# First attention stage written out in one slot order, with second buffers for key words and input and output tiles in every second slot

## The edit

Class `Softmax`, class `LayerNorm` and `over_batches` go, and their code moves into the stage. All engines now run one list of slots, 0 to 133, written out in full, without a loop: slot n takes the scores of head n (of 128), the transposes of head n - 3, and so on, across the batches. The input `xT`, the key words `kh` and `kl` and the latent values `latv` have two buffers by turns of batches. `yT` has 12 places for pairs in place of 8. The input tokens are loaded straight into `X`; sums and layer norm are done there, and the buffers `xtok` and `res` go. The four output tiles of a batch go to slots 20, 22, 24 and 26 counted from the batch's first slot, and VectorE takes each sum at the head of the slot that follows; the four tiles of the last batch have a bank each. The values are projected into `ps_kv` in place of `ps_y`, in the batch's slot 2 in place of 4, and the keys' latent of the next batch in slot 12 in place of 14.

```diff
-def over_batches(slot, eng, lag, ahead=1):
-    def batch(b):
-        for h in range(lag, H):
-            slot(b, h)
-        for h in range(lag):
-            if h < 2:
-                slot(b, H + h)
-            slot(b + 1, h)
-            if h >= 2:
-                slot(b, H + h)
-    for h in range(lag):
-        slot(0, h)
-    with eng.Fori(0, B - ahead) as b:
-        batch(b)
...
-        xT = S.sb("xT", [P, KT, L])
+        xT = [S.sb(f"xT{j}", [P, KT, L]) for j in range(2)]
...
+        kh = [S.sb(f"kh{j}", [P, L], R32) for j in range(2)]
+        kl = [S.sb(f"kl{j}", [P, L], R32) for j in range(2)]
+        latv = [S.sb(f"latv{j}", [P, TT, LD]) for j in range(2)]
...
-        NEXT, VALUES, OUT = H - 2, 4, {H + 4: (0, 1), H + 5: (2, 3)}
+        START, KEYS, VALUES, KEEP_VALUES, OUT, ADD, WRITE = 12, 13, 2, 3, (20, 22, 24, 26), (21, 23, 25, 27), 28
+        LOAD_X, LOAD_TOKENS = 2, 4
+        LAST_OUT, LAST_ADD = NHEAD0 + 4, NHEAD0 + 5
+        SLOTS_ALL = range(LAST_ADD + 1)
...
+            def _(pe):
...
+                latent(0)
+                project(0)
+                for n in SLOTS_ALL:
+                    if n < NHEAD0:
+                        scores(n)
+                    if 0 <= n - BACK0 < NHEAD0:
+                        transposes(n - BACK0, (0, 1))
+                    if batch_at(n, START) is not None and batch_at(n, START) + 1 < B:
+                        latent(batch_at(n, START) + 1)
+                    if pair_ahead(n) is not None:
+                        project(pair_ahead(n))
+                    if pair_behind(n) is not None:
+                        attend(pair_behind(n))
+                    if batch_at(n, VALUES) is not None:
+                        values(batch_at(n, VALUES))
+                    if 0 <= n - BACK0 < NHEAD0:
+                        transposes(n - BACK0, (2,))
+                    for b, t in out_tiles(n, OUT, LAST_OUT):
                         out(b, t)
...
+            def _(dve):
...
+                def add(b, t):
+                    if t == 0:
+                        dve.wait_ge(s_xtok, 16 * (b + 1))
+                        if b >= 1:
+                            dve.wait_ge(s_x, TT * b)
+                    dve.wait_ge(s_out, TT * b + t + 1)
+                    at = X[:, b * TT + t, :]
+                    dve.tensor_tensor(at, out_bank(b, t)[:, 0:D], at, ALU.add).then_inc(s_sum, 1)
+                    dve.wait_ge(s_sum, TT * b + t + 1)
+                    dve.bn_stats(stats[:, t, :], at).then_inc(s_stat, 1)
+                    dve.wait_ge(s_stat, TT * b + t + 1)
+                    dve.bn_aggr(mv[:, t, :], stats[:, t, :]).then_inc(s_mv, 1)
...
+                for n in SLOTS_ALL:
+                    for b, t in out_tiles(n, ADD, LAST_ADD):
+                        add(b, t)
+                    if n < NHEAD0:
+                        mask_max(n)
+                    if 0 <= n - BACK0 < NHEAD0:
+                        copy_turned(n - BACK0, 1)
+                    if 0 <= n - 2 < NHEAD0:
+                        normalise(n - 2)
+                    if pair_ahead(n) is not None:
+                        q_low(pair_ahead(n))
```

More of the change, by code:

```diff
@@ L72, in sem @@
         return self.sems[-1]
-def start_at_one(eng, *sems):
-    for s in sems:
-        eng.sem_inc(s, 1)
 def due(value):
     return not isinstance(value, int) or value > 0
[L86 to L209, removed]
@@ L212, in over_batches @@
-def over_batches(slot, eng, lag, ahead=1):
-    def batch(b):
-        for h in range(lag, H):
-            slot(b, h)
-        for h in range(lag):
-            if h < 2:
-                slot(b, H + h)
-            slot(b + 1, h)
-            if h >= 2:
-                slot(b, H + h)
-    for h in range(lag):
-        slot(0, h)
-    with eng.Fori(0, B - ahead) as b:
-        batch(b)
[L231 to L234, removed]
+BACK0 = 3
@@ L237, in layer0_attention @@
+NHEAD0 = B * H
+NPAIR0 = NHEAD0 // 2
+NY = 12
 def layer0_attention(nc, X, folded, C, A, s_const, meanwhile):
@@ L349, in _ @@
                     pool.memset(C.minus_half[:], -0.5)
[L351 to L355, removed]
+        prob, probT = C.probs[:, 0:4, :], C.probs[:, 4:8, :]
+        negmax, rowsum, recip = (S.sb(n, [P, 4, TT]) for n in ("negmax", "rowsum", "recip"))
+        kh = [S.sb(f"kh{j}", [P, L], R32) for j in range(2)]
+        kl = [S.sb(f"kl{j}", [P, L], R32) for j in range(2)]
@@ L357, in layer0_attention @@
+        latv = [S.sb(f"latv{j}", [P, TT, LD]) for j in range(2)]
         qs = S.sb("qs", [P, 2, 2, L], R32)
         qlow = S.sb("qlow", [P, 2, L], R32)
-        yT = S.sb("yT", [P, NPAIR, L])
-        ln = LayerNorm(S, C, X, TT)
+        yT = S.sb("yT", [P, NY, L])
+        stats, mv, rstd = S.sb("stats", [P, TT, 6]), S.sb("mv", [P, TT, 2]), S.sb("rstd", [P, TT])
+        ps_score = [S.ps(f"ps_score{g}") for g in range(3)]
+        ps_trans = [S.ps(f"ps_trans{g}") for g in range(2)]
         ps_q, ps_y, ps_kv = S.ps("ps_q"), S.ps("ps_y"), S.ps("ps_kv")
+        s_score, s_max, s_exp, s_recip, s_norm, s_trans, s_pt_act, s_pt_dve = (
+            S.sem(n) for n in ("score", "max", "exp", "recip", "norm", "trans", "pt_act", "pt_dve"))
@@ L366, in layer0_attention @@
         s_kl, s_qlo = S.sem("kl"), S.sem("qlo")
-        s_pass_sp = S.sem("pass_sp")
-        LAG = 7
-        NEXT, VALUES, OUT = H - 2, 4, {H + 4: (0, 1), H + 5: (2, 3)}
+        s_sum, s_stat, s_mv, s_var, s_rstd, s_x = (S.sem(n) for n in ("sum", "stat", "mv", "var", "rstd", "x"))
+        START, KEYS, VALUES, KEEP_VALUES, OUT, ADD, WRITE = 12, 13, 2, 3, (20, 22, 24, 26), (21, 23, 25, 27), 28
+        LOAD_X, LOAD_TOKENS = 2, 4
+        LAST_OUT, LAST_ADD = NHEAD0 + 4, NHEAD0 + 5
+        SLOTS_ALL = range(LAST_ADD + 1)
@@ new lines, in batch_at, with out_tiles, out_bank, pair_ahead @@
+        def batch_at(n, step):
+            b, left = divmod(n - step, H)
+            return b if left == 0 and 0 <= b < B else None
+        def out_tiles(n, steps, last):
+            if n == last:
+                return [(B - 1, t) for t in range(TT)]
+            return [(batch_at(n, steps[t]), t) for t in range(TT) if batch_at(n, steps[t]) in range(B - 1)]
+        def out_bank(b, t):
+            return [ps_kv, ps_q, ps_score[0], ps_score[1]][t] if b == B - 1 else ps_kv
+        def pair_ahead(n):
+            return n // 2 + 1 if n % 2 == 0 and n // 2 + 1 < NPAIR0 else None
@@ L373, in layer0_attention, with pair_behind @@
+        def pair_behind(n):
+            return (n - 5) // 2 if n % 2 and 0 <= (n - 5) // 2 < NPAIR0 else None
         with nc.Block() as blk:
@@ L390, in low_words @@
-                def low_words(b, p):
+                    sp.wait_ge(s_q, NPAIR * (b - 1))
+                    if b >= 2:
+                        sp.wait_ge(s_v, b - 1)
+                    sp.dma_start(xT[b % 2][:], A["xT"][b:b + 1, :, :].rearrange("o (k p) t -> p (o k) t", p=P)
+                                 ).then_inc(s_xT, 16)
+                def load_tokens(b):
+                    sp.dma_start(X[:, b * TT:(b + 1) * TT, :], A["x"][b:b + 1, :, :].rearrange("o (t p) d -> p (o t) d", p=P)
+                                 ).then_inc(s_xtok, 16)
@@ L398, in low_words_and_tokens @@
[L398 to L402, removed]
-                low_words(0, 0)
-                with sp.Fori(0, B - 1) as b:
-                    low_words_and_tokens(b)
-                    load_x(b + 1)
-                    low_words(b + 1, 0)
-                low_words_and_tokens(B - 1)
+                        sp.dma_start(qs[to, g % 2, c, :].bitcast(F32),
+                                     qlow[rows, g % 2, :].bitcast(F32)).then_inc(s_qdma[g % 2][c], 16)
@@ L411, in _, with latent @@
+                low_words(0)
+                for n in SLOTS_ALL:
+                    if pair_ahead(n) is not None:
+                        low_words(pair_ahead(n))
+                    if batch_at(n, LOAD_X) is not None and batch_at(n, LOAD_X) + 1 < B:
+                        load_x(batch_at(n, LOAD_X) + 1)
+                    if batch_at(n, LOAD_TOKENS) is not None:
+                        load_tokens(batch_at(n, LOAD_TOKENS))
             @blk.tensor
             def _(pe):
-                def project(b, p):
-                    if due(b * (2 * NPAIR) + 2 * p):
-                        pe.wait_ge(s_qlo, b * (2 * NPAIR) + 2 * p)
+                def latent(b):
+                    pe.wait_ge(s_xT, 16 * (b + 1))
+                    if b >= 2:
+                        pe.wait_ge(s_sum, TT * (b - 1))
@@ L416, in project @@
                     for k in range(KT):
-                        last = pe.matmul(ps_q[:], wqk[:, k, P * p:P * (p + 1)], xT[:, k, :],
+                        last = pe.matmul(ps_kv[:], wdn2[:, k, :, :], xT[b % 2][:, k, :],
+                                         start=k == 0, stop=k == KT - 1)
+                    last.then_inc(s_lat, 1)
+                def project(g):
+                    b, p = divmod(g, NPAIR)
```

(206 more changed lines are left out.)

132 lines of the change are left out of this document (11 added, 121 removed).

## What the kernel has to compute

```python
# x: 8 x 512 x 256; 16 heads of 64; latent of 64
q_blhd = jnp.einsum('bld,dhk->blhk', x_bld, Wq)
latent_bll = jnp.einsum('bld,dc->blc', x_bld, Wkv_down)
k_blhd = jnp.einsum('blc,chk->blhk', latent_bll, Wk_up)
v_blhd = jnp.einsum('blc,chk->blhk', latent_bll, Wv_up)
attn = jnp.einsum('bqhd,bkhd->bhqk', q_blhd, k_blhd) / jnp.sqrt(HD)
attn = jax.nn.softmax(jnp.where(mask, attn, neg_inf), axis=-1)   # causal
y_blhd = jnp.einsum('bhqk,bkhd->bqhd', attn, v_blhd)
...
x = _layernorm(x + jnp.einsum('bqhd,hdo->bqo', y_blhd, Wout), axis=-1)
```

## Baseline

| | before |
|---|---|
| median of 3 runs | 1884.75 us (1883.55 to 1886.87) |
| the profiled execution | 1887.51 us, span 1885.8 us |
| mean granted TensorE clock | 0.962 |
| TensorE busy | 1670.2 us (89%) |
| VectorE busy | 1211.7 us (64%) |
| ScalarE busy | 1017.6 us (54%) |
| GpSimd busy | 551.7 us (29%) |

### One profiled run, no edit

How to read it: one execution, slowest core, us unless ns; L and a number is a source line. 1 busy time by engine, 2 the same in 40 slices (tenths; PEclk the granted TensorE clock), 3 DMA queues, 4 the chain that set the end, 5 groups by cost and what they waited for, 6 DMA issues and landing times. The chain is left out here.

```text
span 1885.8 us, 32987 instructions
## 1 busy us (share of the span) xinstructions
PE 1670.2 (89%) x9124; PEld 1136.5 (60%) x9125; DVE 1211.7 (64%) x4166; ACT 1017.6 (54%) x2528; POOL 551.7 (29%) x683
## 2 busy tenths in 40 slices
PE   6899999999999989997869986799999998799996
PEld 4656665666666566654557754566656665457665
DVE  1886868687776868673744444688888877333345
ACT  1774756566674747472523344366666765653431
POOL 2001010010101010100154438888988873210001
PEclk9999999999999999998979998799999999999998
DMA  5211112021111111102034442978788777100000
GB/s 115 52 36 45 35 28 55 17 62 22 45 34 45 39 39 39 45 18 90 1 101 136 134 93 66 158 136 135 136 136 132 125 114 111 48 6 12 23 23 28
DMA packets 82750, 128.00 MB, mean 68 GB/s; under 512 B 14784, under 2 KB 40848, under 8 KB 82496
## 3 DMA queue, kind: packets, MB, share of 16 engines
q1 hardware_dynamic: 71232, 100.11, 26.0%
q0 software_dynamic: 9664, 25.93, 5.9%
q10 hardware_dynamic: 1728, 0.55, 0.2%
HBM read 73.59 MB, written 35.65 MB: 58 GB/s over the span
## 5 line engine op out<-in xcount | busy, mean ns | idle before, releaser
L136 ACT ACTIVATE c_probs<-c_probs,a_negmax 128x128 f32<-128x128 f32 (+3 forms) x512 | 279.7, 551 | 0.0
L1963 ACT ACTIVATE c_probs<-a_ps_st 128x384 f32<-128x384 f32 (+1 forms) x384 | 189.7, 526 | 130.6 <-PE a_ps_st L1763 127.9
L174 ACT ACTIVATE c_probs<-a_ps_trans 128x512 f32<-128x512 f32 (+1 forms) x256 | 124.8, 488 | 222.7 <-PE a_ps_trans L162 221.8
L126 DVE CUSTOM_DVE_ANT_0 c_probs<-a_ps_score,c_mask 128x128 f32<-128x128 f32 (+3 forms) x512 | 221.1, 487 | 35.2 <-PE a_ps_score L432 17.8
L2115 DVE CUSTOM_DVE_ANT_0 a_junk<-a_ps_score,c_mask 128x128 f32<-128x128 f32 (+3 forms) x512 | 220.7, 487 | 32.9 <-PE a_ps_score L1741 26.5
L615 POOL TENSOR_SCALAR a_rstd<-a_mv 128x4 f32<-128x4 f32 x8 | 1.8, 231 | 781.0 <-DVE a_mv L607 781.0
L162 PE MATMUL a_ps_trans<-c_ident,c_probs 128*128 128x128 f32 x1280 | 194.9, 284 | 39.4 <-DVE c_probs L146 25.6
L162 PEld LDWEIGHTS a_ps_trans<-c_ident,c_probs 128*128 128x128 f32 x1280 | 149.6, 144 | 112.2 <-issue 50.6
L431 PE MATMUL a_ps_score<-a_kh,a_qs 128*128 128x128 f32 (+3 forms) x512 | 168.4, 352 | 24.6 <-DVE a_negmax L126 16.4
L1597 POOL TENSOR_TENSOR a_ms<-a_ms,c_minus_half 128x16 f32<-128x16 f32 x64 | 187.6, 2934 | 0.1
L1763 PE MATMUL a_ps_st<-a_qs,a_ks 128*128 128x512 f32 (+3 forms) x512 | 155.2, 365 | 25.0 <-ACT c_probs L1963 15.0
(11 more groups left out here) (260 smaller groups left out, 3136.0 us busy)
## 6 DMA issues: line engine op xcount, KB each, us to landing
a_qs<-a_qlow SPq DMA_DIRECT2D x128, 128.0 KB, 2.2
bounce<-a_words SPq DMA_DIRECT2D x64, 256.0 KB, 2.0
a_qs<-bounce SPq DMA_DIRECT2D x128, 128.0 KB, 5.4
a_ks<-bounce SPq DMA_DIRECT2D x128, 128.0 KB, 5.9
slot_out<-m_y SPq DMA_DIRECT2D x80, 128.0 KB, 1.7
a_xT<-in_xT SPq DMA_DIRECT2D x8, 512.0 KB
a_xtok<-in_x SPq DMA_DIRECT2D x8, 512.0 KB
token_rows<-c_X SPq DMA_DIRECT2D x8, 512.0 KB, 5.7
```

What stands on the lines that cost most here:

```text
L126: dve.tensor_tensor_reduce(out=self.prob[:, h % 4, QOFF[i]:QOFF[i] + keys], in0=self.ps_score[g][:, at:at + keys], in1=self.C.mask[:, L - ...
L136: act.activation(at, at, ACT.Exp, scale=-1.0, bias=self.negmax[:, h % 4, i:i + 1], accum_out=self.rowsum[:, h % self.ring, i:i + 1]).then_ ...
L1963: act.activation(probT[:, r8, col:col + width], ps_st[item % 2][:, 0:width], ACT.Exp).then_inc(s_stc, 1)
```

## Measured

The edit saved 3.9% of the run time.

The kernel after takes 1811.24 us (1809.39 to 1813.85) against 1885.81 us before; the ratio is 0.9606 with a 95% interval of 0.9589 to 0.9623, so 74.6 us went.

What follows compares the result with a forecast made beforehand. The prediction took TensorE to bound the kernel where the change acts. Savings of 15 + 12 + 10 + 6 + 3 = 46 us, most on TensorE's own path, gave 1839 us, with a range of 1818 to 1862.

Steps and rivals of the forecast that it cites:

- What bounds the stage: From roughly 55 to 865 us TensorE bounds the kernel, busy 45.83 of 50 us; only its idle time and slow clock can shrink.
- slow clock: TensorE at half clock after back edges costs about 3 us where it follows; over seven boundaries, 12 us off.
- The loop's back edge: At seven back edges TensorE waits for stalled VectorE, most of 16.4 us: 15 us off, plus 12 for the clock.
- Head slots and second buffers: At batch boundaries, transposes wait less for normalised rows, 10 us off 25.6; second key-word and input buffers save 3 us.
- Output tiles: Tiles in every second slot no longer wait for the sum of the tile before: 6 us off 7.9.
- The way to a slower kernel: Sums at slot heads delay masks 1.5 us in 28 slots, instruction loading replaces stalls: about 1897 us; chance of slower 0.04.

## Looking back

### Why the prediction was wrong

It had the direction and the place right and the size wrong: 46 us were forecast, 74.6 came. The main cause of the gain is the batch boundary as a whole, which took a batch from 102.3 to 91.6 us, in three parts: the loop (28 us, measured by writing out the loops alone, ratio 0.9851), the order of the slots with the second buffers (28 us, from there to the kernel after with its tiles packed, 0.9704), and the spread of the output tiles (18.5 us, from there to 0.9606).

- **What bounds the stage: the step that failed.** It was said that TensorE bounds the stage, since it was busy 45.83 of 50 us and VectorE 31.18, and every term was then summed from rows of TensorE's waits and from its slow clock. The stretch that was read is the one with the output tiles, where VectorE stands still; a pair of slots without a tile takes 9.47 us where TensorE has work for about 9.1. A ring sets the pace there: 0.7 us of transposes on TensorE, 3.6 us on ScalarE, 5.2 us on VectorE. A pause of 2.48 us put on VectorE in such a slot lengthened the batch by 2.6 us, so VectorE has no slack in it. Packed tiles leave more slots to run at this pace, with some of TensorE's time unfilled, and the sum had no term for that.
- **In TensorE's own rows.** Four rows of waits (normalised rows, maxima, ScalarE's copies, sums) fell from 63.3 to 17.2 us, by 46, where the whole sum had 34 for waits. Most of what is missing is one row that the sum left out: transposes waited 13.4 us for ScalarE's copies before, and 1.1 us after. TensorE's busy time fell by 24.1 us (1670.2 to 1646.1) where the sum had 12, all for the clock. The slow clock behind the six back edges took an estimated 13.5 us (12 us at 0.72 twice, at 0.86 four times); the remaining 10 or so were put at nothing, and their cause was not tested. One reading is that a wait costs more than its row, as matmuls that follow without a wait overlap (a score product's record lasts 0.27 us, and the next one starts 0.11 us later): the pause on VectorE raised TensorE's waits by 2.1 us and its busy time by 0.45 us in a batch at full clock.
- **The loop's back edge: 15 us of stall and 12 us of slow clock forecast, 27 in all; 28 measured by the ratio, 21 in the traces.** There are six taken edges and not seven, as the seventh boundary leaves the loop (VectorE's 14.8 us of standing for nothing came in six times). The stalls (14.1 us of TensorE's waits behind them) and the slow clock had about the size forecast, but the clock was not won back whole: with the loops written out it still fell in two of six batches, at 1.5 us each (100.0 against 98.5 us). That 27 met 28 is in part luck.
- **Head slots and second buffers: 10 and 3 us forecast, 28 measured.** The 10 us off the waits for normalised rows were right (25.6 to 16.1). The row of ScalarE's copies, above, was left out. The sum also took order and buffers for separate terms, and they are not: the merged order with one buffer for the key words made the kernel 13 us slower than the loops alone (0.9932 against 0.9851), as the first scores of a batch waited 2.0 us for the low key word; with two buffers it came to 0.9812. The second key buffer is worth 16 us in the kernel after (0.9693 with one buffer and the key words made two slots later). What remains from 0.9812 to 0.9704 belongs to the full merge of the two slots, the second input buffer, the sums in place and the values' other bank; 15.4 us of waits for ScalarE's copies point to the merge, but it was not run alone.
- **Output tiles: 6 us forecast, 18.5 measured.** The forecast took the waits of a tile for the sum before it, and that mechanism is real: packing the tiles again brought back 7.9 us of them, as many as before. The larger part was not in the sum: VectorE stood 75.5 us for packed tiles and 25.0 for spread ones (127.0 and 105.8 us with its other waits), and three more pairs of slots in a batch have no tile and run at the pace of the ring, 9.4 to 9.8 us for 9.1 us of TensorE's work, an estimated 9.5 us over seven batches. Four pairs of slots take 53.1 us with packed tiles and 49.1 spread. The packed kernel also has seven waits of TensorE for nothing that the profile shows, 5.0 us in all, which are part of its 18.5 us, and takes each sum later in VectorE's slot.
- **The way to a slower kernel**, sums that delay each mask and instruction loading that replaces the stalls, did not come about. VectorE takes a sum while TensorE does the next scores, and between 140 and 780 us no wait of TensorE's for the maxima or for nothing is left.

### What to carry to other kernels

Where several engines are nearly full, ask for each kind of slot what sets its pace, and read it in a slot without the unusual work; the average share, or the stretch at the boundary alone, names the wrong engine, and the pace may be a ring through all of them. Work that only one engine does (here output tiles on TensorE) is best spread over the slots in which that engine is not the limit, as each tile then fills time that is lost anyway; a tile packed beside another starves the engine that is needed later. A new order and a second buffer must be priced together: the same merged order took 13 us more than the loops alone with one buffer and about 7 us less with two.

### What the runs showed of the hardware

- A back edge of an unchanged loop left VectorE idle for 2.2 to 3.0 us with nothing to wait for, 14.8 us in six times; with the loops written out that row reads 0.2 us, once. The Trainium skill, "Runtime: NRT & Kernel Launch", section "Instruction fetch mechanics", says that a taken branch to code outside the window on hand forces a fetch of the target before execution goes on. The stall agrees in its place, but no run here shows the fetch itself. The Trainium skill, "Advanced Engine Details and Errata", section "Control Flow Timing", has about 51 ns for a branch; the 2.2 to 3.0 us measured are what a back edge costs VectorE here, and they decide.
- TensorE ran at 1.2 GHz for some microseconds behind a stall of 2.32 us (granted clock 0.53 from 184 to 188 us; the projection at 3.13 us in place of 1.88). A pause of 2.48 us on VectorE, at one place in seven batches, brought the clock down in only three of them: a batch took 94.2 us at 1.00 and 95.5 at 0.98. The same work in one execution did not always get the same clock.
- A fall of the clock cost a batch most of what TensorE lost by it: at 0.86 over 12 us an estimated 1.7 us, of which 1.5 us showed with the loops written out (100.0 against 98.5 us) and 1.3 us with the pause.
